# A three-stage image kernel: feature convolution in PSUM, expert routing in two banks, attention keys in tiles of 128

## The chip, the cores and the metric

The kernel runs on one core of a Trainium2 chip, in one launch. The metric is device time in microseconds (us). Five engines work beside each other, each in its own fixed order: PE multiplies matrices, DVE does vector work, ACT does activations and copies, POOL here issues gathers by index, SP issues all other transfers. They wait for each other on semaphores.

## The reference, cut to what matters

The input is 8 images of 56 x 56 tokens with 128 channels. For each image:

- Stage 0, a deformable convolution. The image is projected (x @ w_in) and a depthwise 3 x 3 convolution with batch norm and GELU makes features; from these come, per token, 4 groups x 9 sampling points with offsets and softmax masks:

```
samp = bilinear_sample(img, iy, ix, Hin, Win)
jnp.einsum('nghwpc,nhwgp->nhwgc', samp, mask_sm)
```

  then an output projection, layer norm, residual, a 128-512-128 GELU network, layer norm, residual.
- Stage 1, a group norm and a dense 3 x 3 convolution, added to the image.
- Stage 2, an attention-like part and a gated network of 64 experts whose weights come from HBM.
- Stage 3, self-attention of the normalised tokens of an image with themselves (keys, queries and values are the same 3136 tokens; the softmax is made as exp(score - peak), its sum comes from a column of ones beside the values), then a router that picks 2 of 8 experts per token, all 8 being computed and weighted.

## The kernel before, in words

All 25088 tokens go through stage 0 in 196 tiles of 128 tokens. For a tile, DVE makes 36 index columns, POOL issues 36 gathers (L552), DVE multiplies what came by the weights (L1233, `got`) and sums it (L1235, `samp`), and PE, ACT and DVE do the rest (`backs`). There are two `got` buffers, so POOL may start tile t + 2 only when `samp` of tile t is done:

```
if t >= 2:
    pool.wait_ge(sampled, t - 1)
```

The other stages work per image, on 28 rows of 112 tokens, in 7 chunks of 4 rows (448 tokens). An image enters them when its last tile has left stage 0, so they run beside the gathers of the next image; the last image's run alone, after the last gather (the tail).

The order of every engine's work is written out by hand: generators yield a due time for each piece, and `weave` emits pieces by due time. A gather tile has a period of 45.3 in these units, which are meant as microseconds; they set the order alone, and every engine runs through its order as fast as its waits let it. A piece that waits holds back all that stands behind it on its engine.

The parts that the change touches:

- `feeds`, for images 1 to 7 in the first 1200 us: DVE convolves the padded image in `rows` with 9 taps over all 3136 positions, adding into `wide` (first tap L1147, the others L1145). Both lie in SBUF. ACT makes the features from it (L917), SP stores them and then loads the next image.
- Attention (`score` L691 and L693, `mix` L702, ACT's exp L1077): for each chunk of queries, 28 steps, one per row of 112 keys. A step is 4 products of 448 columns for the scores, an exp, and 4 products of 129 columns with the values, which `token_norm` writes straight into `val` (112 partitions). Scores go round three PSUM banks, PE being three steps ahead of the exp; `mix` adds in banks 3 and 4. At a chunk's end ACT copies the sums (L1085).
- `routes`: chunk j is routed while attention works on chunk j + 1. After the router, 8 products of 512 columns (4 rows x 2 halves of the experts, L886) go to bank 5 one after the other; DVE adds each, weighted, with 4 instructions (L1446) before the next may be written.
- `backs`: x1 is turned on PE, copied by ACT (`x1T`, L953), multiplied (L616), GELU (L957, with a load of its table before and one of the exp table behind, L960), multiplied (L622).

## Time and profile before

| | us |
|---|---|
| median of 3 runs (10376.82 to 10396.78) | 10382.57 |
| the profiled execution | 10379.42 |
| its span, first to last instruction | 10377.6 |
| PE busy | 6483.5 (62%) |
| DVE busy | 6150.8 (59%) |
| ACT busy | 2658.6 (26%) |
| POOL busy | 6840.6 (66%) |

The span is what the profile shows between the first and the last instruction; the execution takes 1.8 us more. In 40 slices of 259 us (busy tenths; PEclk is the granted clock in tenths of 2.4 GHz):

```profile
PE   4444344785558745675567744686558745686688
DVE  5555556656755666566655666666665566556323
POOL 5777777766777577766777677766777677765000
PEclk6656566896779866797778967797769967797889
```

Each image leaves a hump on PE with a high clock (attention) and, at the same place, a dip on POOL. POOL ends in the 37th slice; what follows is the tail of the last image. No engine is busy over two thirds of the span.

### The profile page before, as it was taken

To read this page: it belongs to the slowest core of one execution; us is meant where nothing else is said; L and a number is where in the kernel's file an instruction comes from. 1 tells how busy PE (TensorE), PEld (TensorE's weight loads), DVE (VectorE), ACT (ScalarE), POOL (GpSimd) and SP (SyncE) were. 2 spreads that over 40 slices of the span, in tenths; PEclk is the share of its full clock that TensorE was granted. 3 is DMA by queue.
4 is the path that set the end of the run, shared out by engine and by line. 5 is a ranking of instruction groups with operands and counts; after the bars stand their busy time and mean duration, and the time that the engine had idled before them with its cause. 6 is when DMAs were issued, how large, how long until landed. Compare 5 with 4: busy or idle time off the path is not lost.

```text
span 10377.6 us, 109901 instructions
## 1 busy us (share of the span) xinstructions
PE 6483.5 (62%) x37220; PEld 4661.8 (45%) x37220; DVE 6150.8 (59%) x14211; ACT 2658.6 (26%) x6227; POOL 6840.6 (66%) x7064
## 2 busy tenths in 40 slices
PE   4444344785558745675567744686558745686688
PEld 3333222563346523564336622564336623464366
DVE  5555556656755666566655666666665566556323
ACT  3232211322222212222222212232223212222122
POOL 5777777766777577766777677766777677765000
PEclk6656566896779866797778967797769967797889
DMA  4333325212342125212242124211252124311300
GB/s 140 107 120 113 106 71 179 58 52 66 102 135 57 48 71 173 64 52 67 75 161 57 50 69 158 78 53 51 77 174 58 48 70 138 98 55 46 107 32 5
DMA packets 551227, 893.16 MB, mean 86 GB/s; under 512 B 147056, under 2 KB 275312, under 8 KB 548604
## 3 DMA queue, kind: packets, MB, share of 16 engines
q0 software_dynamic: 225792, 462.87, 15.9%
q1 hardware_dynamic: 324872, 423.25, 12.1%
q8 instruction: 296, 4.85, 0.2%
q14 instruction: 267, 2.19, 0.1%
HBM read 788.29 MB, written 97.26 MB: 85 GB/s over the span
## 4 chain that ended last, share of the span: by engine, by line
POOL 43%; PE 20%; DVE 18%; issue 15%; ACT 3%; DMA 1%; SPq 0%; DVEq 0%; POOLq 0%; ACTq 0%
POOL got L552 43%; PE bank L702 6%; DVE samp L1235 6%; DVE got L1233 4%; PE bank L691 4%; PE bank L886 3%; DVE xt L1446 2%; PE bank L632 2%; PE bank L693 1%; PE bank L562 1%; PE back_bank L616 1%; DMA ring<-in_e_w 0%; DVE st L1258 0%; ACT wide L1077 0%; ACT hT L957 0%
## 5 line engine op out<-in xcount | busy, mean ns | idle before, releaser
L552 POOL DMA_INDIRECT got<-patch_table,idx x7056 | 6835.4, 969 | 2734.9 <-issue 2131.1
L702 PE MATMUL bank<-rows,wide 112*112 112x129 f32 x12544 | 1750.5, 285 | 202.4 <-ACT wide L1077 200.2
L702 PEld LDWEIGHTS bank<-rows,wide 112*112 112x112 f32 x12544 | 1636.5, 185 | 518.0 <-ACT wide L1077 287.4
L1235 DVE TENSOR_REDUCE samp<-got 128x128 f32<-128x4608 f32 x196 | 1550.4, 7910 | 6.8
L1233 DVE TENSOR_TENSOR got<-got,front_bank 128x4608 f32<-128x4608 f32 x196 | 969.7, 4947 | 709.9 <-DMA got<-patch_table,idx 708.6
L691 PE MATMUL bank<-flat 128*112 128x448 f16 x4704 | 1198.1, 364 | 11.9 <-DVE flat L1382 9.6
L1077 ACT ACTIVATE wide<-bank 112x448 f32<-112x448 f32 x1568 | 810.0, 540 | 1259.3 <-PE bank L693 1256.3
L1446 DVE SCALAR_TENSOR_TENSOR xt<-bank,share,xt 112x128 f32<-112x128 f32 x1792 | 627.6, 350 | 700.4 <-PE bank L886 652.6
L886 PE MATMUL bank<-c_r_w,u4T 128*112 128x512 f32 x896 | 578.6, 732 | 482.7 <-DVE xt L1446 321.5
L580 PE MATMUL front_bank<-c_w_om,featT 128*128 128x108 f32 x392 | 113.4, 383 | 943.4 <-issue 600.0
L691 PEld LDWEIGHTS bank<-flat 128*112 128x112 f16 x4704 | 604.9, 135 | 121.4 <-issue 29.1
L1250 DVE TENSOR_TENSOR y<-back_bank,c_b_fc 128x128 f32<-128x128 f32 x196 | 57.1, 291 | 900.8 <-PE back_bank L622 900.3
L693 PE MATMUL bank<-peak,minus 128*112 128x448 bf16 x1568 | 566.4, 361 | 0.0
L580 PEld LDWEIGHTS front_bank<-c_w_om,featT 128*128 128x128 f32 x392 | 87.8, 263 | 1030.2 <-issue 1023.8
L948 ACT COPY sampT<-back_bank 128x128 f32<-128x128 f32 x196 | 51.4, 262 | 1707.4 <-PE back_bank L605 1707.4
L886 PEld LDWEIGHTS bank<-c_r_w,u4T 128*112 128x112 f32 x896 | 155.5, 203 | 641.5 <-DVE xt L1446 457.2
L632 PE MATMUL bank<-rows,fused 128*128 128x448 f32 x1008 | 423.2, 577 | 4.9 <-DVE rows L1308 4.9
L605 PE MATMUL back_bank<-c_ident,samp 128*128 128x128 f32 x196 | 77.6, 396 | 554.0 <-DVE samp L1235 553.9
L593 PE MATMUL bank<-c_w_in,flat 128*128 128x128 f32 x1792 | 353.3, 360 | 75.8 <-ACT hb L902 60.1
L593 PEld LDWEIGHTS bank<-c_w_in,flat 128*128 128x128 f32 x1792 | 313.7, 263 | 121.7 <-ACT hb L902 72.7
L616 PE MATMUL back_bank<-x1T,c_w_fc 128*128 128x128 f32 x1568 | 301.3, 352 | 51.3 <-ACT x1T L953 51.3
L622 PE MATMUL back_bank<-c_w_fc,hT 128*128 128x128 f32 x1568 | 272.0, 328 | 86.5 <-ACT hT L957 86.3
(226 smaller groups left out, 9120.3 us busy)
## 6 DMA issues: line engine op xcount, KB each, us to landing
ring<-in_e_w SPq DMA_DIRECT2D x1024, 256.0 KB
got<-patch_table,idx POOLq DMA_INDIRECT x7056
patch_table<-ring SPq DMA_DIRECT2D x224, 256.0 KB, 2.2
rows<-in_xT SPq DMA_DIRECT2D x8, 1822.0 KB, 9.7
features<-sel SPq DMA_DIRECT2D x8, 1568.0 KB, 5.8
featT<-features SPq DMA_DIRECT2D x196, 64.0 KB
xin<-in_x SPq DMA_DIRECT2D x196, 64.0 KB
x_dram<-x SPq DMA_DIRECT2D x196, 64.0 KB
```

The lines of the kernel that those rows point to most:

```text
L552: pool.indirect_dma_start(got[:, t % 2, k], None, table, bass.IndirectOffsetOnAxis(ap=idx[:, t % 3, k:k + 1], axis=0))\
L593: nc.tensor.matmul(out[:, k * C:(k + 1) * C], stage[:, i % 4, step:step + P], cst["w_in"][:], start=(k == 0), stop=False, skip_group_check ...
L616: mm = nc.tensor.matmul(back_bank[:, j * P:(j + 1) * P], cst["w_fc1"][:, j * P:(j + 1) * P], x1T[:], start=True, stop=True)
L632: mm = nc.tensor.matmul(bank[j % 2][:, 0:CT], fused[:, k, :], grows[:, r:r + CROWS, k % 3:k % 3 + W], start=(k == 0), stop=(k == 8))
L691: nc.tensor.matmul(bank[g % 3][0:TT, 0:CT], a[:, t * TT:(t + 1) * TT], b[:, j * CT:(j + 1) * CT], start=(a is b), stop=False)
L693: nc.tensor.matmul(bank[g % 3][0:TT, 0:CT], minus1[:], peak[:, j * CT:(j + 1) * CT], start=False, stop=True).then_inc(score_ready.sem, 1)
L702: mm = nc.tensor.matmul(bank[3 + a // 2][0:TT, (a % 2) * V1:(a % 2 + 1) * V1], E[:, g % 4, a * TT:(a + 1) * TT], val[:, t, :], start=(t == ...
L886: nc.tensor.matmul(bank[5][0:TT, 0:4 * C], u4T[:, a * TT:(a + 1) * TT], cst["r_w"][:, k * 4 * C:(k + 1) * 4 * C], start=True, stop=True)\
L1077: S.activation(E[:, g % 4], bank[g % 3][0:TT, 0:CT], ACT.Exp).then_inc(E_ready.sem, 1)
L1233: V.tensor_tensor(v, v, w, ALU.mult).then_inc(weighted, 1)
L1235: V.tensor_reduce(samp[:].rearrange("p (g c) -> p g c", g=GROUPS), got[:, s].rearrange("p (g k) (q c) -> p g c (k q)", g=GROUPS, q=4), AX. ...
L1446: ins = V.scalar_tensor_tensor(x, bank[5][0:TT, e * C:(e + 1) * C], share[:, a, 4 * k + e:4 * k + e + 1], x, ALU.mult, ALU.add)
```

## The change

Four things are changed together.

1. The feature convolution of images 1 to 7 is done in 7 chunks of 448 positions. Each chunk has its 9 taps, which add in a PSUM bank (4 and 5 by turns); ACT copies the chunk to `wide`. The due times of the 63 taps are 1.6 apart, those of the 9 before were 11 apart.
2. Routing uses banks 5 and 2 by turns. Product i now waits for the additions of product i - 2; its due time is 3.4 earlier. Bank 2 is taken from the scores, which go round banks 0 and 1, PE being two steps ahead.
3. Key tiles hold 128 tokens: 25 tiles (the last of 64) in place of 28. A chunk's due length goes from 66 to 71, so a step's from 2.36 to 2.84. DVE writes the normalised rows to `un`, and SP puts them into the 128-row tiles of `val` by 7 transfers per chunk, 49 per image, inside SBUF. DVE waits for the transfers of chunk j - 2 before it writes chunk j to `un`, PE for all of them before attention.
4. In `backs`, the first product of the small network and the GELU are due 0.6 and 2 earlier, and the GELU table is asked for right behind the copy of `x1T`.

```diff
-STEPS = CHUNKS * IT
+KT = -(-HW // P)
+STEPS = CHUNKS * KT
...
-        self.tap = 11.0 if n else 3.4
-        self.feat = self.begin + 9.3 * self.tap + (4 if n else 2)
+        self.tap = 1.6 if n else 3.4
+        self.feat = self.begin + (64 * self.tap + 4 if n else 9.3 * self.tap + 2)
...
-        self.chunk = 66.0
-        self.step = self.chunk / IT
+        self.chunk = 71.0
+        self.step = self.chunk / KT
+def key_rows(t):
+    return min(P, HW - t * P)
+def key_parts(j):
+    parts = []
+    for a in range(CH):
+        tok, end = (j * CH + a) * TT, (j * CH + a + 1) * TT
+        while tok < end:
+            count = min(end, (tok // P + 1) * P) - tok
+            parts.append((a, tok - (j * CH + a) * TT, tok // P, tok % P, count))
+            tok += count
+    return parts
+def key_pieces(s, j):
+    return sum(len(key_parts(i)) for i in range(s, j, 2))
...
-        val = rows[0:TT, 0:IT * V1].rearrange("p (a c) -> p a c", a=IT)
+        val = rows[:, 0:KT * V1].rearrange("p (a c) -> p a c", a=KT)
...
-        E = wide[0:TT, 0:4 * CT].rearrange("p (s t) -> p s t", s=4)
+        E = wide[:, 0:4 * CT].rearrange("p (s t) -> p s t", s=4)
...
-                            sp.wait_ge(conv_done, n)
+                            sp.wait_ge(conv_done, 1 + (n - 1) * CHUNKS)
...
+                            yield at.scatter + 9 * j + 4.5
+                            u3_ready.wait(sp, n, j + 1)
+                            for a, row, tile, key, count in key_parts(j):
+                                sp.dma_start(val[key:key + count, tile, 0:C], un[row:row + count, j % 2, a, :])\
+                                    .then_inc(val_landed[j % 2].sem, 16)
+                        for j in range(CHUNKS):
...
-                        yield now + 20
+                        yield now + 19.4
...
-                    j, t = divmod(g, IT)
-                    if g >= 3:
-                        E_ready.wait(pe, n, g - 2)
+                    j, t = divmod(g, KT)
+                    keys, k = slice(t * P, t * P + key_rows(t)), key_rows(t)
+                    out = bank[g % 2][0:k, 0:CT]
+                    if g >= 2:
+                        E_ready.wait(pe, n, g - 1)
-                        nc.tensor.matmul(bank[g % 3][0:TT, 0:CT], a[:, t * TT:(t + 1) * TT],
-                                         b[:, j * CT:(j + 1) * CT], start=(a is b), stop=False)
-                    nc.tensor.matmul(bank[g % 3][0:TT, 0:CT], minus1[:], peak[:, j * CT:(j + 1) * CT],
+                        nc.tensor.matmul(out, a[:, keys], b[:, j * CT:(j + 1) * CT], start=(a is b), stop=False)
+                    nc.tensor.matmul(out, minus1[:, 0:k], peak[:, j * CT:(j + 1) * CT],
-                    j, t = divmod(g, IT)
+                    j, t = divmod(g, KT)
+                    k = key_rows(t)
-                                              E[:, g % 4, a * TT:(a + 1) * TT], val[:, t, :],
-                                              start=(t == 0 and a % 2 == 0), stop=(t == IT - 1), skip_group_check=True)
+                                              E[0:k, g % 4, a * TT:(a + 1) * TT], val[0:k, t, :],
+                                              start=(t == 0 and a % 2 == 0), stop=(t == KT - 1), skip_group_check=True)
...
-                            turn(lambda a: cols(2 + j % 2, a), lambda a: val[:, j * CH + a, 0:C], TT)\
+                            turn(lambda a: cols(2 + j % 2, a), lambda a: un[:, j % 2, a, :], TT)\
...
+                        for s in range(2):
+                            val_landed[s].wait(pe, n, 16 * key_pieces(s, CHUNKS))
-                        for g in range(3):
+                        for g in range(2):
-                            if g + 3 < STEPS:
-                                score(n, g + 3)
+                            if g + 2 < STEPS:
+                                score(n, g + 2)
...
-                                yield now + 29 + 3.4 * i
+                                yield now + 29 + 3.4 * max(i - 1, 0)
-                                else:
-                                    expert_read.wait(pe, n, j * 2 * CH + i)
-                                nc.tensor.matmul(bank[5][0:TT, 0:4 * C], u4T[:, a * TT:(a + 1) * TT],
+                                elif i >= 2:
+                                    expert_read.wait(pe, n, j * 2 * CH + i - 1)
+                                nc.tensor.matmul(bank[5 - 3 * (i % 2)][0:TT, 0:4 * C], u4T[:, a * TT:(a + 1) * TT],
...
+                    def copy_conv(n, j):
+                        act.wait_ge(conv_done, 2 + (n - 1) * CHUNKS + j)
+                        S.copy(wide[:, j * CT:(j + 1) * CT], bank[4 + j % 2][:, 0:CT]).then_inc(conv_copied, 1)
-                        act.wait_ge(conv_done, n + 1)
+                        if n == 0:
+                            act.wait_ge(conv_done, 1)
+                        else:
+                            act.wait_ge(conv_copied, n * CHUNKS)
...
+                        if n:
+                            steps += [(at.begin + at.tap * (9 * j + 9.5), copy_conv, j) for j in range(CHUNKS)]
...
-                        yield now + 19.5
+                        yield now + 19.3
-                        yield now + 21.5
+                        S.preload_act_table_set("gelu_and_others")
+                        yield now + 19.5
...
-                            S.activation(E[:, g % 4], bank[g % 3][0:TT, 0:CT], ACT.Exp).then_inc(E_ready.sem, 1)
-                            if g % IT == IT - 1:
-                                j = g // IT
+                            k = key_rows(g % KT)
+                            S.activation(E[0:k, g % 4], bank[g % 2][0:k, 0:CT], ACT.Exp).then_inc(E_ready.sem, 1)
+                            if g % KT == KT - 1:
+                                j = g // KT
...
+                    def taps(k, r, rows):
+                        return (irows[:, r + k // 3:r + k // 3 + rows, k % 3:k % 3 + W], cst["dw_w"][:, k:k + 1])
-                        for k in range(9):
-                            yield at.begin + at.tap * k
-                            if k == 0:
-                                dve.wait_ge(image_landed, 16 * (n + 1))
-                                if n:
-                                    dve.wait_ge(feat_made, n)
-                            view = irows[:, k // 3:k // 3 + H, k % 3:k % 3 + W]
-                            tap = cst["dw_w"][:, k:k + 1]
-                            if k:
-                                dve.wait_ge(conv_step, n * 8 + k)
-                                ins = V.scalar_tensor_tensor(conv3, view, tap, conv3, ALU.mult, ALU.add)
-                            else:
-                                ins = V.tensor_scalar(conv3, view, tap, None, ALU.mult)
-                            ins.then_inc(conv_step if k < 8 else conv_done, 1)
+                        if n == 0:
...
+                        else:
+                            for j in range(CHUNKS):
+                                g = (n - 1) * CHUNKS + j
+                                acc = bank[4 + j % 2][:, 0:CT].rearrange("p (h w) -> p h w", w=W)
+                                for k in range(9):
+                                    yield at.begin + at.tap * (9 * j + k)
+                                    if j == k == 0:
+                                        dve.wait_ge(image_landed, 16 * (n + 1))
+                                    view, tap = taps(k, j * CROWS, CROWS)
+                                    if k:
+                                        dve.wait_ge(conv_step, 8 * g + 8 + k)
+                                        ins = V.scalar_tensor_tensor(acc, view, tap, acc, ALU.mult, ALU.add)
+                                    else:
+                                        if g >= 2:
+                                            dve.wait_ge(conv_copied, g - 1)
+                                        ins = V.tensor_scalar(acc, view, tap, None, ALU.mult)
+                                    ins.then_inc(conv_step if k < 8 else conv_done, 1)
...
-                                token_norm(n, j, 2 * CHUNKS + j + 1, lambda a: val[:, j * CH + a, 0:C], u3_ready)
+                                if j >= 2:
+                                    u3_turned.wait(dve, n, j - 1)
+                                    val_landed[j % 2].wait(dve, n, 16 * key_pieces(j % 2, j))
+                                token_norm(n, j, 2 * CHUNKS + j + 1, lambda a: un[:, j % 2, a, :], u3_ready)
...
-                                    ins = V.scalar_tensor_tensor(x, bank[5][0:TT, e * C:(e + 1) * C],
+                                    ins = V.scalar_tensor_tensor(x, bank[5 - 3 * (i % 2)][0:TT, e * C:(e + 1) * C],
```

PE, in the middle of the routing of a chunk (image 0, chunk 1): `c_r_w,u4T` is the experts' product, `rows,wide` are the values' products, `flat` and `peak,minus1` the scores. Before:

```order
L886 MATMUL bank5<-c_r_w,u4T 112x512 [waits expert_read]
L702 MATMUL bank3<-rows,wide 112x129 [waits E_ready]
L702 MATMUL bank3<-rows,wide 112x129
L702 MATMUL bank4<-rows,wide 112x129 x2
L691 MATMUL bank1<-flat 112x448 [waits E_ready]
L691 MATMUL bank1<-flat 112x448 x2
L693 MATMUL bank1<-peak,minus1 112x448
L622 MATMUL back_bank<-c_w_fc2,hT 128x128 [waits hT_ready]
L622 MATMUL back_bank<-c_w_fc2,hT 128x128 x3
L886 MATMUL bank5<-c_r_w,u4T 112x512 [waits expert_read]
L702 MATMUL bank3<-rows,wide 112x129 [waits E_ready]
```

Now:

```order
L920 MATMUL bank5<-c_r_w,u4T 112x512 [waits expert_read]
L734 MATMUL bank3<-rows,wide 112x129 [waits E_ready]
L734 MATMUL bank3<-rows,wide 112x129
L734 MATMUL bank4<-rows,wide 112x129 x2
L723 MATMUL bank0<-flat 128x448 [waits E_ready]
L723 MATMUL bank0<-flat 128x448 x2
L724 MATMUL bank0<-peak,minus1 128x448
L920 MATMUL bank2<-c_r_w,u4T 112x512 [waits expert_read]
```

Each expert product goes to the other bank than the one before it, the scores to two banks, and one attention step stands between two expert products, where there was one or there were two.

DVE, in the feeding of image 1, between the two layer norms of a tile (`y` is the tile). Before:

```order
L1145 SCALAR_TENSOR_TENSOR wide<-rows,c_dw_w,wide 128x3136 [waits conv_step]
L1219 TENSOR_SCALAR y<-y,mv,rs 128x128 [waits std_ready]
L1220 TENSOR_TENSOR y<-y,g1 128x128 [waits back_step]
L1221 TENSOR_TENSOR y<-y,b1 128x128 [waits back_step]
L1222 TENSOR_TENSOR x1<-y,xin 128x128 [waits back_step]
L1250 TENSOR_TENSOR y<-back_bank,c_b_fc2 128x128 [waits x1_ready,m_ready]
```

Now:

```order
L1206 SCALAR_TENSOR_TENSOR bank5<-rows,c_dw_w,bank5 128x448 [waits conv_step]
L1282 TENSOR_SCALAR y<-y,mv,rs 128x128 [waits std_ready]
L1283 TENSOR_TENSOR y<-y,g1 128x128 [waits back_step]
L1284 TENSOR_TENSOR y<-y,b1 128x128 [waits back_step]
L1285 TENSOR_TENSOR x1<-y,xin 128x128 [waits back_step]
L1206 SCALAR_TENSOR_TENSOR bank5<-rows,c_dw_w,bank5 128x448 [waits conv_step] x4
L1210 TENSOR_SCALAR bank4<-rows,c_dw_w 128x448 [waits conv_copied]
```

One tap over 3136 positions has become several taps over 448, spread among the tile's pieces.

SP, behind the experts' weights of image 0 (`ring`): new are the transfers of a chunk's values (`rows<-un`), in 7 pieces. `featT` is the features' load for a later tile.

```order
L522 DMA ring<-in_e_w2 128x512 [waits w_used] x2
L551 DMA rows<-un 112x128 [waits u3_ready]
L551 DMA rows<-un 16x128
L551 DMA rows<-un 96x128
L551 DMA rows<-un 32x128
L551 DMA rows<-un 80x128
L551 DMA rows<-un 48x128
L551 DMA rows<-un 64x128
L457 DMA featT<-features 128x128 [waits feat_stored,om_ready]
```

The first transfer of a chunk waits until its rows are normalised, and the features' load stands behind it.

## Rows read from the trace of the kernel before

**Rows 1.** Waits of the whole run: engine, line, released by: us, times, longest.
```profile
POOL got L552 <- DVE samp L1235: 535.6, 59, 13.4
```

**Rows 2.** Groups on POOL, 0 to 1200 us (count; busy, mean ns; idle, releasers).
```profile
L552 POOL DMA_INDIRECT got<-patch_table,idx x778 | 891.5, 1146 | 303.4 <-issue 236.8 <-DMA patch_table<-ring 66.6
```

**Rows 3.** The same group, 2100 to 2560 us.
```profile
L552 POOL DMA_INDIRECT got<-patch_table,idx x310 | 293.1, 946 | 168.6 <-issue 92.3 <-DVE samp L1235 76.3
```

**Rows 4.** Timeline of POOL, 131 to 138 us (start, length, [idle before]).
```profile
132.43 0.94 POOL L552 DMA_INDIRECT got<-patch_table,idx  x1 [0.30 <-issue]
133.67 3.34 POOL L552 DMA_INDIRECT got<-patch_table,idx  x1 [0.30 <-issue]
```

**Rows 5.** Timeline of DVE over the same time.
```profile
132.73 3.46 DVE L1145 SCALAR_TENSOR_TENSOR wide<-rows,c_dw_w,wide 128x3136 f32<-128x3136 f32 x1
```

**Rows 6.** Groups by form, whole run, DVE.
```profile
L1145 DVE SCALAR_TENSOR_TENSOR wide<-rows,c_dw_w,wide 128x3136 f32<-128x3136 f32 x64 | 222.5, 3476 | 0.5
...
L1382 DVE TENSOR_TENSOR flat<-bank,flat 128x448 f16<-128x448 f32 x56 | 34.4, 613 | 1.6 <-ACT flat L1067 1.6
...
L1446 DVE SCALAR_TENSOR_TENSOR xt<-bank,share,xt 112x128 f32<-112x128 f32 x1792 | 627.6, 350 | 700.4 <-PE bank L886 652.6 <-issue 0.2
```

**Rows 7.** Timeline of DVE, 2161 to 2290 us, the gathered tiles alone.
```profile
2161.78 4.96 DVE L1233 TENSOR_TENSOR got<-got,front_bank 128x4608 f32<-128x4608 f32 x1
...
2218.37 4.95 DVE L1233 TENSOR_TENSOR got<-got,front_bank 128x4608 f32<-128x4608 f32 x1
```

**Rows 8.** Timeline of POOL, 2163 to 2176 us.
```profile
2175.36 0.94 POOL L552 DMA_INDIRECT got<-patch_table,idx  x1 [11.38 <-DVE samp L1235]
```

**Rows 9.** Timeline of PE, 2160 to 2208 us.
```profile
2176.08 2.05 PE L886 MATMUL bank<-c_r_w,u4T 128*112 128x512 f32 x2 [9.89 <-DVE xt L1446]
...
2200.44 1.16 PE L622 MATMUL back_bank<-c_w_fc,hT 128*128 128x128 f32 x8 [2.43 <-ACT hT L957]
```

**Rows 10.** Waits of DVE, 2100 to 2560 us.
```profile
DVE xt L1446 <- PE bank L886: 56.6, 27, 5.2
```

**Rows 11.** Waits of PE, 2100 to 2560 us.
```profile
PE bank L886 <- DVE xt L1446: 33.1, 11, 10.2
...
PE bank L702 <- ACT wide L1077: 13.4, 13, 5.7
```

**Rows 12.** Timeline of ACT: two chunk ends, six chunks apart.
```profile
1940.47 0.65 ACT L1085 COPY mixed<-bank 112x258 f32<-112x258 f32 x2 [3.62 <-PE bank L702]
...
2436.76 0.65 ACT L1085 COPY mixed<-bank 112x258 f32<-112x258 f32 x2 [1.67 <-PE bank L702]
```

**Rows 13.** Groups on DVE, 1941.5 to 2437 us.
```profile
L1235 DVE TENSOR_REDUCE samp<-got 128x128 f32<-128x4608 f32 x9 | 71.2, 7912 | 0.3
```

**Rows 14.** Timeline of PE in the tail, 9935 to 10063 us.
```profile
9935.55 1.04 PE L702 MATMUL bank<-rows,wide 112*112 112x129 f32 x8
...
9937.19 1.04 PE L702 MATMUL bank<-rows,wide 112*112 112x129 f32 x8
...
10003.68 1.11 PE L886 MATMUL bank<-c_r_w,u4T 128*112 128x512 f32 x2 [0.78 <-DVE xt L1437]
...
10061.93 1.11 PE L886 MATMUL bank<-c_r_w,u4T 128*112 128x512 f32 x2 [0.78 <-DVE xt L1437]
```

**Rows 15.** Timeline of PE, the last chunk's experts.
```profile
10345.09 2.05 PE L886 MATMUL bank<-c_r_w,u4T 128*112 128x512 f32 x2 [0.78 <-DVE xt L1437]
10348.82 2.05 PE L886 MATMUL bank<-c_r_w,u4T 128*112 128x512 f32 x2 [1.68 <-DVE xt L1446]
```

**Rows 16.** One line's transfers: the output's store.
```profile
L526 SPq DMA_DIRECT2D out_dram<-xt x56: 317/339/434, 2025.0 to 10374.8; - x56
...
DMA to landing us min/median/max: 2.2/2.5/4.9
```

**Rows 17.** Windows: busy us (count) by engine, PEclk, DMA share, GB/s.
```profile
0.00:1200.00 1200.00, 541.89 (x2474) 415.11 (x2474) 682.21 (x874) 372.01 (x967) 896.06 (x786) 0.63 0.37 119
2100.00:2560.00 460.00, 312.02 (x1805) 237.56 (x1804) 288.93 (x731) 116.21 (x270) 291.70 (x310) 0.81 0.19 54
```

15 lines of the change are left out of this document (14 added, 1 removed).

## The prediction

> **What bounds the kernel now.** I read the waits of POOL first, since its gathers run through most of the span. A gather takes 0.94 us and the next starts 1.25 us after it [rows 4], so a tile of 36 costs 45.0 us and 196 tiles 8820 us. Two things are added. First, POOL stood 535.6 us, in 59 waits, for `samp` of two tiles before [rows 1]. Second, a gather took 1146 ns on average in the first 1200 us, 946 ns in an attention stretch [rows 2, 3]: 0.200 x 778 = 156 us. With the start's 66.6 us [rows 2] these make up nearly all of the time to the end of the gathers. The tail of the last image follows it, with POOL idle.
>
> The long gathers: one took 3.34 us from 133.67 on, while a tap over 3136 positions ran on DVE from 132.73 to 136.19 [rows 4, 5]. It ended when the gather's own work could follow the tap. In the attention stretch DVE was busy 289 of 460 us [rows 17], with instructions that read one operand in PSUM among them (L1446, 0.35 us each [rows 6]), and gathers kept 946 ns.
>
> The waits for `samp`: DVE took up tiles at 2161.78 and 2218.37 [rows 7], 56.6 us apart, not 45.0. POOL stood 11.38 us before a tile [rows 8]. DVE itself waited for the experts' products, 56.6 us in 460 [rows 10], and PE for DVE's additions, 33.1 us in the same time [rows 11]: with one bank the two go by turns, and when DVE is away for a tile (4.96 [rows 7] + 7.91 [rows 13] = 12.9 us), PE stands, 9.89 us in one case, and comes back with a product of 2.05 us that takes 1.11 at the high clock [rows 9, 14].
>
> So the attention stretch is worth a sum of its own. In the tail, without tiles, a chunk takes 10061.93 - 10003.68 = 58.25 us [rows 14]. Beside gathers six chunks took 2436.76 - 1940.47 = 496.3 us [rows 12], with 9 tiles in them [rows 13]. A tile thus costs the stage h = (496.3 - 6 x 58.25) / 9 = 16.3 us. Due times put 66 / 45.3 = 1.457 tiles in a chunk, so a tile's period is 58.25 / 1.457 + 16.3 = 56.3 us, as seen. DVE may fall 45.0 - 12.9 = 32 us behind before POOL waits. Over 462 / 45.3 = 10.2 tiles the sum gives 10.2 x 11.3 - 32 - 11.3 = 72 us of waiting per image; the stretch of image 0 has 76.3 [rows 3], seven images 535.6. The formula holds, so I use it for the changed kernel.
>
> **Feature convolution: -150 us.** Of 72 taps, 9 belong to image 0 and end before the gathers. Of the other 63, 56 are the long form (3.48 us [rows 6]), and stretch a gather by 3.34 - 0.94 = 2.4 us: 134 us; the 7 first taps are bounded by the same 2.4, 17 us; together 151, beside the 156 found above. The new taps read one operand in SBUF and add in PSUM. Bounds: all 156 us come back, or, if only the length of DVE's instructions counts, none do. I take 150, since PSUM-fed instructions left the gathers at 946 ns.
>
> The Trainium skill ("SBUF — State Buffer", Who interferes with whom) says that a DVE instruction with two SBUF inputs contends only with a GpSimd instruction that reads SBUF, and infers that making descriptors needs the write side. By that the taps would not have held the gathers at all and this part would be worth 0. Rows 4 and 5 show the opposite, so the trace decides. The same section says that DVE with one SBUF input, outside its 2-port modes, doesn't contend; by that the whole 156 us come back.
>
> What it costs DVE: a tap over 448 positions by the nearest row is 0.61 us (L1382 [rows 6]), by its share of a long tap 3.48 / 7 = 0.50; I take 0.65 with the wait for the tap before. 63 x 0.65 = 41 us per image, for at most 9 x 3.48 = 31 before, within 63 x 1.6 = 101 due us: 0.41. The rest of DVE's work there is (682 - 8 x 31) / 1200 = 0.36 [rows 17], 0.41 at the faster pace. Together 0.82, so the 32 us of slack hide it. ACT's 7 copies of about 0.55 us and SP's earlier wait cost nothing, as neither is near its bound.
>
> **Attention beside gathers: 535.6 to 77 us of waiting, -459 us.** A step costs PE 9937.19 - 9935.55 = 1.64 us at the high clock [rows 14], its columns don't change with 128 keys, so a chunk without tiles is 58.25 - 3 x 1.64 = 53.3 us. Due times now put 71 / 45.3 = 1.567 tiles in it: the period is 53.3 / 1.567 + h = 34.0 + h, over 497 / 45.3 = 11 tiles.
>
> What h becomes is the largest unknown. Two banks let DVE be 3.4 due us further ahead of PE, so that PE's stop under a tile is shorter by up to that. They don't remove the stop: PE's product i waits for additions that are due 1.9 before it, as before. And this counts while experts are due, 24 of 71 due us: 3.4 / 3 = 1.1. The GELU's earlier place can spare up to the 2.43 us that PE stood for it [rows 9]. Against that PE is two steps ahead of the exp, not three: its waits for the exp are 13.4 us in 460 [rows 11], 1.6 a tile, and may double. In 7 places an exp of the router now falls between the early table load and the GELU, with two more loads each; that is within the same doubt. Bounds: 3.0 less (all of the lead, waits for the exp as now) and 2 more (16.3 + 2 = 18.3). I take 1.0 less, h = 15.3: period 49.3, waits 11 x 4.3 - 32 - 4.3 = 11 us per image, 77 in seven. At h = 13.3 they are 0, at 16.3 they are 11 x 5.3 - 37 = 21 an image, 147; at 18.3 they are 11 x 7.3 - 39 = 41, 287. From h = 13.9 on, period 47.9, POOL stands again.
>
> **Tail: -46 us.** 21 steps less: 21 x 1.64 = 34.4 us. The last chunk's experts run alone, 10348.82 - 10345.09 = 3.73 us each [rows 15], of which 1.68 is PE's wait for DVE. With two banks two of them share one such loop: 8 x 3.73 / 2 = 14.9 us less, I take 14. Against that PE waits for the values' last transfers: 7 issues of 0.34 us and a landing of 2.5 us, the nearest row being a store [rows 16], less what the squares and the peak take anyway: 2.4 us lost, between 0 and 4.9. In the other images this is within DVE's slack. Bound above: 51, with the small waits before experts; and 19 more if DVE enters the tail without a lag.
>
> **Sum.** 10379.4 - 150 - 459 - 46 = 9724 us, against the profiled execution's own time. The median of the runs is 3 us higher, which is inside their spread.
>
> **The rivals.**
> 1. Lockstep stays: h is 16.3 to 18.3, since DVE's absence stops PE just as before and the shorter run ahead of the exp eats the rest. For it: the waits' distance in due times is unchanged, and a tile still takes 12.9 us out of DVE's order. Against it: less work per period. It gives 147 to 287 us of waiting, so 9794 to 9934 us.
> 2. The clock. PE's clock was 0.81 with PE busy 68%, and 0.63 with 45% [rows 17]. PE will have 3.3 steps less per period. If it falls to the low level more often, a step costs up to 1.64 us more; three such steps a period are 4.9 us, h = 20.2, 11 x 9.2 - 41 = 60 an image, 420 in all: 10067 us. The Trainium skill ("TensorE: Matmul & The Clock Gate", HAM oscillation) has PE fall back after idle gaps; the product of 2.05 us behind 9.89 us of idle agrees. Against it: fewer and shorter gaps, not more.
> 3. The taps still hold the gathers (length alone counts): 9724 + 150 = 9874 us.
> 4. Slower than before: with two score banks the exp gets into the step's own loop. 1400 steps in all; the gain of 655 us is gone once each costs 655 / 1400 = 0.47 us more, and at 0.6 us the time is 10379 + 0.13 x 1400 = 10560 us. Against it: with three banks PE waited for the exp 13 times in 460 us [rows 11], in which it did some 170 steps, so it has room.
>
> **How the numbers follow.** Forecast (waiting below 147 us, gathers freed) 0.58; lockstep 0.25; clock 0.07; taps 0.07; slower 0.02; the rest, a gain lost in some other way, 0.01. The low end is 156 + 536 + 51 = 743 less, 9636; I set 9630. The high end reaches past lockstep and the taps' case to 9980. Faster by over 0.2% (about what a measurement of this kernel tells from no change) 0.97, within it 0.01, slower 0.02.
>
> **What would show it.** The group of gathers in the first 1200 us near 946 ns instead of 1146: the taps. POOL's waits for `samp` near 77 us: attention; tiles taken up 49 us apart there, and DVE's waits for the experts' products gone. A tail chunk of 53.3 us, and the last experts 1.9 us apart. It is wrong if POOL waits over 200 us, if gathers stay long while taps run, or if PE waits for the exp in most steps.

## The result and the profile after

The changed kernel takes 10015.8 us (median of 4 runs, 10008.8 to 10022.3) against 10379.7 us of the kernel before (10371.5 to 10396.8): a ratio of 0.965, 95% interval 0.963 to 0.966. It is faster, as forecast, but by 364 us in place of 656, and the time lies above the range of 9630 to 9980. The profiled execution took 10022.3 us with a span of 10020.5.

The span is 357 us shorter. The gathers' own length, POOL's waits for `samp`, and the time from the last gather's end to the end of the span (the tail) share it out:

| us | before | after | difference | predicted |
|---|---|---|---|---|
| gathers, their own length | 6835.4 | 6693.1 | -142 | -150 |
| POOL's waits for `samp` | 535.6 | 349.5 | -186 | -459 |
| tail | 801.6 | 774.7 | -27 | -46 |

So the middle row holds nearly the whole miss: 273 of 292 us. The row that answers to [rows 1], then the gathers of the first 1200 us [rows 2] (count; busy, mean ns; idle):

```profile
POOL got L582 <- DVE samp L1298: 349.5, 61, 15.0
```

```profile
L582 POOL DMA_INDIRECT got<-patch_table,idx x903 | 855.2, 947 | 339.7 <-issue 275.0 <-DMA patch_table<-ring 64.7
```

A gather takes 947 ns there, where it took 1146. The timeline shows why, DVE above and POOL below: three taps of 448 positions run beside gathers of the ordinary length (start, length). Before, a tap stretched one to 3.34 us [rows 4, 5].

```profile
220.41 2.12 DVE L1206 SCALAR_TENSOR_TENSOR bank<-rows,c_dw_w,bank 128x448 f32<-128x448 f32 x3
```

```profile
220.74 0.95 POOL L582 DMA_INDIRECT got<-patch_table,idx  x1 [0.30 <-issue]
221.99 0.95 POOL L582 DMA_INDIRECT got<-patch_table,idx  x1 [0.30 <-issue]
```

The waits of DVE and PE over the whole run say what became of the attention stage (us, times, longest). The kernel before:

```profile
DVE y L1250 <- PE back_bank L622: 900.3, 170, 11.3
DVE xt L1446 <- PE bank L886: 652.6, 317, 5.2
...
PE bank L702 <- ACT wide L1077: 200.2, 162, 6.4
```

And after:

```profile
DVE y L1313 <- PE back_bank L652: 1168.8, 182, 13.1
DVE xt L1512 <- PE bank L920: 256.4, 168, 3.9
...
PE bank L734 <- ACT wide L1122: 448.2, 239, 6.9
```

The second routing bank did its work: DVE's waits for the experts' products fell by 396 us. But two others grew. PE waits 248 us more for exps, and DVE waits 268 us more for the last product of the tile's small network (L652). The place where this happens is the same in each tile. Between the first and the seventh chunk end of images 0 to 6 there are 70 tiles' GELUs, and in all 70 PE stood for an exp between the start of the GELU and the last product, 3.14 us on average (1.4 to 6.0). In the kernel before it did so in 34 of 63, 1.01 us on average. ACT, after the copy of `x1T`, near the end of image 0's attention (start, length, [idle <- released by]):

```profile
2281.72 0.27 ACT L996 COPY x1T<-back_bank 128x128 f32<-128x128 f32 x1 [2.09 <-PE back_bank L642]
2282.01 1.28 ACT L997 ACT_TABLE_LOAD   x1
2283.30 1.14 ACT L1001 ACTIVATE hT<-back_bank,c_b_fc 128x128 f32<-128x128 f32 x4
2284.46 1.28 ACT L1004 ACT_TABLE_LOAD   x1
2285.76 0.98 ACT L1122 ACTIVATE wide<-bank 128x448 f32<-128x448 f32 x2
```

PE and DVE over the same time:

```profile
2282.04 1.16 PE L646 MATMUL back_bank<-x1T,c_w_fc 128*128 128x128 f32 x8 [0.35 <-ACT x1T L996]
2286.35 1.40 PE L734 MATMUL bank<-rows,wide 128*112 128x129 f32 x8 [3.15 <-ACT wide L1122]
2287.68 1.33 PE L723 MATMUL bank<-flat 128*64 128x448 f16 x3
2288.80 0.58 PE L724 MATMUL bank<-peak,minus 128*64 128x448 bf16 x1
2289.32 1.71 PE L652 MATMUL back_bank<-c_w_fc,hT 128*128 128x128 f32 x8
```

```profile
2291.06 0.29 DVE L1313 TENSOR_TENSOR y<-back_bank,c_b_fc 128x128 f32<-128x128 f32 x1 [10.50 <-PE back_bank L652]
```

To be seen: the GELU is done at 2284.44, but the product that uses it (L652) starts at 2289.32. It stands behind a step of attention in PE's order, that step waits 3.15 us for an exp, and the exp stands behind the GELU and a table load in ACT's order. DVE stands 10.50 us with everything behind it. PE's granted clock in six chunks (1799 to 2295) is 0.89, against 0.90 before (1941 to 2437), so the clock is not the reason.

### The profile page after: what moved, and what is told of

The parts are those of the page before. It is cut to its first block, busy times and chain, and to the rows that moved or that the text cites. A ratio compares the mean times of both kernels' runs of the same rounds, so it can differ in the third digit from the quotient of the medians.

```text
span 10020.5 us, 106413 instructions
## 1 busy us (share of the span) xinstructions
PE 6304.1 (63%) x35204; PEld 4308.3 (43%) x35204; DVE 6232.4 (62%) x14589; ACT 2642.4 (26%) x6122; POOL 6698.4 (67%) x7064
## 4 chain that ended last, share of the span: by engine, by line
POOL 41%; DVE 20%; PE 19%; issue 15%; ACT 4%; DMA 1%; SPq 0%; DVEq 0%; POOLq 0%; ACTq 0%
POOL got L582 41%; DVE samp L1298 7%; PE bank L734 5%; DVE got L1296 5%; PE bank L723 3%; PE bank L662 3%; PE bank L920 3%; DVE xt L1512 1%; PE bank L724 1%; PE back_bank L652 1%; PE bank L592 1%; ACT L997 1%; ACT L1004 1%; DVE st L1321 1%; ACT hT L1001 0%
## 5 line engine op out<-in xcount | busy, mean ns | idle before, releaser
L582 POOL DMA_INDIRECT got<-patch_table,idx x7056 | 6693.1, 949 | 2546.9 <-issue 2131.4
L734 PE MATMUL bank<-rows,wide 128*112 128x129 f32 (+1 forms) x11200 | 1610.7, 290 | 449.3 <-ACT wide L1122 448.2
L734 PEld LDWEIGHTS bank<-rows,wide 128*112 128x112 f32 (+1 forms) x11200 | 1476.2, 188 | 799.1 <-ACT wide L1122 558.4
L1298 DVE TENSOR_REDUCE samp<-got 128x128 f32<-128x4608 f32 x196 | 1554.6, 7931 | 6.7
L1122 ACT ACTIVATE wide<-bank 128x448 f32<-128x448 f32 (+1 forms) x1400 | 740.5, 541 | 1430.3 <-PE bank L724 1427.3
L723 PE MATMUL bank<-flat 128*128 128x448 f16 (+1 forms) x4200 | 1099.6, 373 | 14.6 <-DVE flat L1448 12.2
L1512 DVE SCALAR_TENSOR_TENSOR xt<-bank,share,xt 112x128 f32<-112x128 f32 x1792 | 626.7, 350 | 308.3 <-PE bank L920 256.4
L920 PE MATMUL bank<-c_r_w,u4T 128*112 128x512 f32 x896 | 538.3, 700 | 321.4 <-DVE xt L1512 186.3
L724 PE MATMUL bank<-peak,minus 128*128 128x448 bf16 (+1 forms) x1400 | 517.4, 370 | 0.0
L723 PEld LDWEIGHTS bank<-flat 128*128 128x128 f16 (+1 forms) x4200 | 423.0, 103 | 201.4 <-issue 52.4
L646 PEld LDWEIGHTS back_bank<-x1T,c_w_fc 128*128 128x128 f32 x1568 | 264.1, 255 | 127.6 <-ACT x1T L996 126.3
```

The lines of the kernel that those rows point to most:

```text
L582: pool.indirect_dma_start(got[:, t % 2, k], None, table, bass.IndirectOffsetOnAxis(ap=idx[:, t % 3, k:k + 1], axis=0))\
L646: mm = nc.tensor.matmul(back_bank[:, j * P:(j + 1) * P], cst["w_fc1"][:, j * P:(j + 1) * P], x1T[:], start=True, stop=True)
L723: nc.tensor.matmul(out, a[:, keys], b[:, j * CT:(j + 1) * CT], start=(a is b), stop=False)
L724: nc.tensor.matmul(out, minus1[:, 0:k], peak[:, j * CT:(j + 1) * CT], start=False, stop=True).then_inc(score_ready.sem, 1)
L734: mm = nc.tensor.matmul(bank[3 + a // 2][0:TT, (a % 2) * V1:(a % 2 + 1) * V1], E[0:k, g % 4, a * TT:(a + 1) * TT], val[0:k, t, :], start=( ...
L920: nc.tensor.matmul(bank[5 - 3 * (i % 2)][0:TT, 0:4 * C], u4T[:, a * TT:(a + 1) * TT], cst["r_w"][:, k * 4 * C:(k + 1) * 4 * C], start=True ...
```

## The experiments

The range behind a time is that of its 4 runs; a ratio is against the kernel before on the same chip, with its 95% interval. Where a run is set against the changed kernel or another run, the two can be from different chips; the kernel before took 10375 to 10380 us (medians) beside all of them. The kernels are named by what they leave or change.

**Theory A** (held first): two score banks let ACT's stops reach PE; the shorter run ahead of the exp costs what the second routing bank gives. **Rival B**: the lead matters little and h grew for another reason. **Rival C**: part 4, GELU due earlier and the early table request, is what costs.

**1. Convolution alone.** The kernel before with part 1 of the change.

> The kernel before with the feature convolution in PSUM alone (part 1). If PSUM-fed taps leave POOL's descriptor work alone: the gathers' busy time falls by about 142 us, as it did in the whole change (6835 to 6693), POOL's waits for samp stay near 536 us, and the time is 10380 - 142 = about 10238 us. If part of the gathers' gain came from the other parts (gathers in the attention stretch), less than 100 us falls. If the 63 short taps load DVE so that POOL waits more in feeding, the waits rise above 560.

10216.0 us (10212.4 to 10223.4), ratio 0.984 (0.983 to 0.986), 162 us less. Gathers 6688.5 us, POOL's waits 529.0: the first expectation, and 22 us below its 10238. The 63 short taps of an image take 43 us of DVE (0.69 us each), the 9 long ones took 31, and POOL doesn't see it.

**2. One routing bank, three score banks**, the rest as changed:

```diff
-                    out = bank[g % 2][0:k, 0:CT]
+                    out = bank[g % 3][0:k, 0:CT]
-                        for g in range(2):
+                        for g in range(3):
...
-                                yield now + 29 + 3.4 * max(i - 1, 0)
+                                yield now + 29 + 3.4 * i
-                                nc.tensor.matmul(bank[5 - 3 * (i % 2)][0:TT, 0:4 * C], ...
+                                nc.tensor.matmul(bank[5][0:TT, 0:4 * C], ...
```

> The changed kernel with part 2 undone: routing in bank 5 alone at the old due times, scores on three banks, PE three steps ahead of the exp. Theory A (the two-step lead makes PE stand for ACT: its waits of the values' product for the exp rose from 200 to 448 us, and DVE then waits for the tile's last product, 900 to 1169 us): those waits go back to about 200 and 900, h falls back to 16.3 or 17, waits for samp to about 150 to 200 us, time 9820 to 9870, faster than the changed kernel. Theory B (routing in two banks gives at least what the shorter lead costs, h grew for another reason): PE's and DVE's waits at the experts come back (253 to 650 us) and the time is the same or up to 100 us longer, 10016 to 10120.

10268.1 us (10260.6 to 10272.7), 252 us slower than the changed kernel, beyond both expectations. Theory A falls: with PE three steps ahead its waits for the exp are the same (447.4 against 448.2 us), and POOL waits 568.1 us. What two score banks cost by themselves is not shown, since the second routing bank is one of the three.

**3. Part 4 undone.**

```diff
-                        yield now + 19.4
+                        yield now + 20
...
-                        yield now + 19.3
+                        yield now + 19.5
                         act.wait_ge(x1_turned, t + 1)
...
-                        S.preload_act_table_set("gelu_and_others")
-                        yield now + 19.5
+                        yield now + 21.5
```

> The changed kernel with part 4 undone: first product of the small network, copy of x1T and GELU at their old due times, no early request of the GELU table. Theory A: the GELU's place matters little against the lead; the time is within 40 us of 10016, rather longer. Theory C (the earlier GELU holds ACT in its order before the exps are written, and the seven router exps between table and GELU load tables twice more): waits for samp fall from 350 by over 80 us and the time is below 9940.

9791.0 us (9784.9 to 9794.6), 225 us faster than the changed kernel; POOL's waits 133.4 us. Rival C holds.

**4. Chunk 75.** `self.chunk = 75.0` in place of 71.0.

> The changed kernel with a chunk's due length of 75 in place of 71, so that 1.656 tiles stand in a chunk instead of 1.567. If a tile costs the attention stage a fixed time h (here about 18 us) the period of a tile falls from 34.0 + h to 32.2 + h = 50.2 us, over 11.6 tiles of an image: waits fall from 350 us by about 100, time about 9915 us. If the stretches' length is set by the order and not by a fixed h (h itself grows with more tiles between steps), the time stays within 30 us of 10016.

9965.3 us (9961.2 to 9969.8): 50 us less, half of what a fixed h gives, and not where it was expected. POOL's waits fell by 10 us only (339.3), the gathers' own length by 18 and the tail by 24, where a chunk took 51.5 us in place of 53.9.

For C two reasons were left. **D**: it is the order. GELU ahead of an exp puts PE's last product behind a step that waits for that exp. **E**: the early table request itself.

**5. No early request**, due times as changed (one line less).

> The changed kernel without the early request of the GELU table, all due times as changed. Theory D (what costs the 225 us of part 4 is the order: GELU stands ahead of an exp that PE needs, so PE's last product of the small network stands behind a step that waits for that exp): the order of exps is the same, only the doubled loads at seven router exps go, the time falls by at most 30 us, 9985 to 10016. Theory E (the early load itself costs, as it keeps ACT from an exp and is loaded twice at times): the time falls to near 9791, by over 150 us.

9994.1 us (9993.5 to 9999.5): 22 us. E explains a tenth.

**6. GELU alone back at 21.5**, no request; the product and the copy stay at 19.4 and 19.3.

> The changed kernel with the GELU alone back at its old due time of 21.5 and no early table request; the first product (19.4) and the copy (19.3) stay where the change put them. Theory D: an exp is written ahead of the GELU again, DVE's wait for the tile's last product falls from 1169 to about 1025 us, and the time is 9791 within 25 us. Theory E: the same time too, so that e5 tells D and E apart. If the product's earlier place was what cost, the time stays above 9950.

9786.3 us (9784.8 to 9794.3), POOL's waits 129.4. The GELU's place alone is worth 208 us (from run 5). The same place in a tile as shown above, ACT first, then PE, then DVE:

```profile
2254.77 0.27 ACT L996 COPY x1T<-back_bank 128x128 f32<-128x128 f32 x1 [2.09 <-PE back_bank L642]
2254.93 0.55 ACT L1121 ACTIVATE wide<-bank 128x448 f32<-128x448 f32 x1
2255.50 1.28 ACT L1000 ACT_TABLE_LOAD   x1
2256.80 1.14 ACT L1000 ACTIVATE hT<-back_bank,c_b_fc 128x128 f32<-128x128 f32 x4
```

```profile
2256.09 1.04 PE L734 MATMUL bank<-rows,wide 128*112 128x129 f32 x8
2257.06 0.76 PE L723 MATMUL bank<-flat 128*64 128x448 f16 x3
2257.65 0.35 PE L724 MATMUL bank<-peak,minus 128*64 128x448 bf16 x1
2257.99 1.16 PE L652 MATMUL back_bank<-c_w_fc,hT 128*128 128x128 f32 x8
```

```profile
2259.19 0.29 DVE L1312 TENSOR_TENSOR y<-back_bank,c_b_fc 128x128 f32<-128x128 f32 x1 [5.58 <-PE back_bank L652]
```

One exp (2254.93) goes ahead of the GELU and costs it 0.55 us. PE does its step while ACT is at the GELU, the last product starts at 2257.99, right when its input is there, and DVE waits 5.58 us, not 10.50.

**7. Parts 2 and 4 undone** (the edits of 2 and 3 together).

> Parts 2 and 4 both undone: convolution in PSUM, key tiles of 128, chunk 71, three score banks, routing in bank 5, old GELU order. With h = 16.8 as before, a period is 34.0 + 16.8 = 50.8 us, the waits for samp 11 x 5.5 - 32 - 5.5 = 23 an image, 161 us in all, time about 9850; two banks for routing are then worth 60 us. If the GELU's place cost 225 us with two score banks alone, the time is near that of the run with one routing bank and the new GELU place, 10268, and above 10150. If it costs the same with three score banks, 10268 - 225 = 10043.

10003.1 us (9994.7 to 10017.8), POOL's waits 311.9. Part 4 costs 265 us with three score banks and 225 with two, so the number of banks isn't what makes it cost. Two routing banks (with the scores on two) are worth 212 us here and 252 in run 2. The first expectation, of 9850, missed by 150 us; the third, 10043, by 40.

**8. Part 4 undone and chunk 75.**

> The changed kernel with the old GELU order and a chunk's due length of 75. With h = 15.1 the period falls from 49.1 to 47.3 us: 11.6 x 2.3 - 32 is below nothing, so the attention stretch adds no wait; of 133 us some 60 or more go, time 9700 to 9735. If the waits come from other stretches (a gain of 50 us alone was seen with the new GELU order) it is 9740 to 9790.

9835.3 us (9828.1 to 9844.4): 44 us slower than run 3, outside both expectations. The formula with a fixed h has its limit here. In run 3 a chunk of image 0 with two tiles' small networks in it took 78 to 85 us and one with a single tile 71; here two took 80 to 94. So what a tile costs is not fixed. That it depends on where in the chunk, and so beside which piece of routing, the tile falls is the likely reason and was not taken apart.

**9. Exps 2.0 earlier**, GELU and request left where the change put them:

```diff
-                            yield at.attend + at.step * g + 0.5
+                            yield at.attend + at.step * g - 1.5
```

> The changed kernel, GELU and table request where the change put them, but ACT's exps of attention due 2.0 earlier (step - 1.5 in place of + 0.5); PE's order is untouched. Theory D (what costs is how many exps that PE's order asks for before the last product of the small network are written behind the GELU): that number falls from 3.5 / 2.84 = 1.2 to 1.5 / 2.84 = 0.5, as with the GELU at 21.5, so DVE's wait for that product falls from 1169 to about 1025 and the time to 9790 to 9840. If the GELU's distance to x1T costs by itself (ACT standing for the product), it stays above 9950.

9682.4 us (9676.5 to 9684.4), ratio 0.933 (0.932 to 0.935): 333 us faster than the changed kernel by one number, and faster than the forecast. The waits of the whole run:

```profile
POOL got L582 <- DVE samp L1298: 31.1, 25, 4.0
```

```profile
DVE y L1313 <- PE back_bank L652: 887.2, 175, 10.5
```

```profile
PE bank L734 <- ACT wide L1122: 104.9, 111, 5.5
```

The direction is D's, the size is more than D gave (9790 to 9840). DVE's wait for the last product fell further than expected (887.2, not 1025 us); PE's waits for the exp fell to a quarter, more than in run 6 (288.1 us), so the exps were late at other places too. The same stretch of ACT shows the GELU still right behind the copy and the request, and two exps behind it. But two exps in a row stand ahead of the copy, where the changed kernel has one, so that PE has its step's exp in hand and isn't held:

```profile
2238.89 0.96 ACT L1122 ACTIVATE wide<-bank 128x448 f32<-128x448 f32 x2
2241.51 0.27 ACT L996 COPY x1T<-back_bank 128x128 f32<-128x128 f32 x1 [1.66 <-PE back_bank L642]
2241.79 1.28 ACT L997 ACT_TABLE_LOAD   x1
2243.09 1.14 ACT L1001 ACTIVATE hT<-back_bank,c_b_fc 128x128 f32<-128x128 f32 x4
2244.25 1.28 ACT L1004 ACT_TABLE_LOAD   x1
2245.54 0.96 ACT L1122 ACTIVATE wide<-bank 128x448 f32<-128x448 f32 x2
```

**10. DVE's addition at 28** in place of 25, on run 6 (root at 29.5, norm at 30.5, store at 32.5 instead of 26.5, 27.5 and 31).

> The run with the GELU alone at its old place, and DVE's addition behind the last product due at 28 in place of 25 (root 29.5, norm 30.5, store 32.5). DVE stood 993 us for this product, some 5 us a tile, with experts' additions behind it in its order. If DVE's order bounds the attention stretch, one expert's additions (1.4 us) and more slip in ahead of the wait, it falls below 700 us, waits for samp fall from 129 to 60 or less, time 9710 to 9740. If PE bounds it there, the wait only moves to DVE's other places and the time stays within 20 us of 9786.

9760.6 us (9755.6 to 9764.4). DVE's wait fell from 992.5 to 768.4 us, POOL's from 129.4 to 102.1: 26 us, a gain between the two expectations, and neither wait came down to what the first one gave.

**11. Both**: run 10 with the exps 2.0 earlier.

> As the one with the addition at 28, and the exps due 2.0 earlier as well: then no exp that PE needs before the last product stands behind the GELU (its due 21.5 against exps up to 21.0). If theory D holds also below 0.5 exps, another 0.5 of a stop of about 3 us a tile goes, some 1.5 x 60 tiles = 90 us of slack, of which what POOL still waits can be gained: 9680 to 9720. Otherwise equal to the run before within 20 us.

9667.3 us (9662.3 to 9669.0), ratio 0.932 (0.930 to 0.933), 93 us less than run 10, and below the range expected. The fastest, though run 16 can't be told from it.

**12. Addition at 31** (root at 32.2, norm at 32.7, store at 32.9).

> The same as with the addition at 28, but at 31 (root 32.2, norm 32.7, store 32.9). If the wait for the product is what counts it goes almost whole (5.6 us after the norm of x1, two more exps' time), and the time is 10 to 40 us below the run with 28; if the later end of a tile delays an image's entry into its other stages, or collides with the corner weights behind it, it is equal or longer.

9794.3 us (9789.5 to 9801.6), 34 us slower than with 28, although DVE's wait for the product fell to 391.1 us. A wait that gets smaller is no gain where the work behind it gets late: DVE's waits moved to the experts' products (333.2 us against 288.1) and the norm's (`y` for ACT's `rs`, 261.1 against 142.2), and POOL's waits rose from 102.1 to 130.3.

Then it was still open whether the loss goes with the number of exps, and whether before had it.

**13. Exps 1.0 earlier** (step - 0.5) on the changed kernel.

> The changed kernel with the exps 1.0 due earlier (step - 0.5). The number of exps between the GELU and the small network's last product in PE's order is 1.23 in the changed kernel, 0.53 with exps 2.0 earlier; here (2.5 / 2.84) 0.88. If the loss goes with that number, DVE's wait for the last product is about half way (1169 and 887, so 1030), waits for samp near 180, time 9830 to 9870. If what helped was another thing, such as the exp ahead of the sums' copies at a chunk's end or PE never finding an exp missing, the time jumps and is within 30 us of 9682 or of 10016.

9838.0 us (9836.0 to 9841.1), POOL's waits 183.3, DVE's for the last product 1026.6: half way, as D has it.

**14. Run 2 with the exps 2.0 earlier** (three score banks, one routing bank).

> Three score banks, routing in bank 5 alone, GELU where the change put it, and the exps 2.0 earlier; without the last it took 10268. If the exps' place is the cause whatever the banks, it gains as much as the changed kernel did, 334 us less what one routing bank holds back: 9930 to 9990. If two score banks were needed for the loss, it gains under 60 us.

9901.1 us (9887.6 to 9915.7): 367 us less than run 2, and 29 below the range expected. The cause doesn't need two score banks. Against run 9, routing in two banks is worth 219 us.

**15. The kernel before, exps 1.6 earlier**, its only edit (step - 1.1).

> The kernel before with one edit: exps 1.6 due earlier (step - 1.1 in place of + 0.5). Between its GELU at 21.5 and the last product at 23.5 stood 1.5 / 2.36 = 0.64 exps, now none. If before had the same loss at half the size, DVE's wait for the last product falls from 900 to 750 or less, waits for samp from 536 to 350 to 450 and the time to 10190 to 10290. If the loss came only with the change (GELU ahead of an exp), the time stays within 30 us of 10379.

10260.9 us (10259.4 to 10264.3), ratio 0.989 (0.988 to 0.991): 114 us less. POOL's waits fell to 404.5 us; DVE's for the last product fell to 841.6 only, not to 750. PE stood for an exp between GELU and last product in none of 63 tiles, where it had in 34. So the kernel before had a smaller form of the same loss.

**16. GELU at 21.5 and exps 2.0 earlier.**

> The changed kernel with the GELU at 21.5, no early table request, and the exps 2.0 earlier; DVE's addition at its place of 25. No exp that PE needs stands behind the GELU. If GELU place and exps' place are one cause, and POOL waits only 31 us with the exps alone, there is little left: 9655 to 9685, at most 25 us below 9682. If they add (231 and 334 us), POOL's waits are used up all the same, so the chunks must be shorter (below 84.8 for the last) while the time gains under 30 us.

9669.0 us (9661.2 to 9672.6), 13 us below run 9, with 20.1 us of POOL's waits left. Since those are nearly used up, the time alone can't show whether the two add, but the chunks can: six of them (mean of images 0 to 6) took 501.0 us in the changed kernel, 468.8 with the GELU late, 453.9 with the exps early and 449.4 with both, where the sum of the two gains would give 421.7. They don't add: in the main they remove the same stops.

The table goes by how many exps, in due times, are written behind the GELU though PE's order asks for them before the last product. That product is due at 23.5, 4.0 behind the changed kernel's GELU, and an exp 0.5 ahead of the step that uses it, so it is 3.5 us of due time at 2.84 a step. "Stops" are the tiles, of the 70 above, in which PE stood for an exp between the GELU's start and the last product, with the mean over all 70.

| GELU due | exps moved by | exps between | stops, mean us | time, us | POOL's waits, us |
|---|---|---|---|---|---|
| 19.5 | 0 (changed) | 3.5 / 2.84 = 1.23 | 70, 3.14 | 10015.8 | 349.5 |
| 19.5 | -1.0 (13) | 0.88 | 42, 1.80 | 9838.0 | 183.3 |
| 19.5 | -2.0 (9) | 0.53 | 14, 0.30 | 9682.4 | 31.1 |
| 21.5 | 0 (6) | 0.53 | 28, 0.77 | 9786.3 | 129.4 |
| 21.5 | -2.0 (16) | 0 | 0, 0 | 9669.0 | 20.1 |

For either place of the GELU the time falls with the number, but runs 9 and 6 have the same and differ by 104 us. Part of that is fewer stops, and part comes from exps that are ready at other places: in the tail, where no GELU stands, a chunk took 52.4 us in run 9 and 53.9 in run 6, and PE's waits for the exp in six chunks 1.9 us against 8.2. It was not taken apart which of ACT's other pieces (roots, copies, the sums at a chunk's end) held them.

## Why the prediction was wrong

**Feature convolution, -150: right.** -142 in the trace, -162 by run 1. The taps took 0.69 us, predicted 0.65, and were hidden. The case that taps still hold the gathers is refuted by the rows at 220 us. The prediction reads one thing too strongly, that rows 4 and 5 show the opposite of what it cites: a gather reads its index column (`idx`) in SBUF, and against such an instruction the cited rule allows the hold. The last section comes back to this.

**Attention beside gathers, -459: wrong, -186 came.** The step that failed is h, what a tile costs the attention stage: "The GELU's earlier place can spare up to the 2.43 us that PE stood for it", with the doubt about the exp set at 1.6 a tile. Over six chunks the rows that answer to [rows 12] are 495.7 us apart:

```profile
1798.55 0.65 ACT L1130 COPY mixed<-bank 112x258 f32<-112x258 f32 x2 [2.57 <-PE bank L734]
...
2294.22 0.65 ACT L1130 COPY mixed<-bank 112x258 f32<-112x258 f32 x2 [1.22 <-PE bank L734]
```

A chunk without tiles takes 53.9 us in the tail (predicted 53.3). Due times put 6 x 71 / 45.3 = 9.4 tiles in six chunks, so h = (495.7 - 6 x 53.9) / 9.4 = 18.3 us, the upper bound of the prediction, not 15.3; with the 9 tiles that are there, which is how the prediction came to its 16.3, it is 19.1, beyond the bound. In run 6 the six chunks took 468.0 us, h = 15.4; in run 3 465.2, h = 15.1. The distance of two tiles in these stretches (DVE's products with `got`, mean) needs no such count: 55.9 us before, 52.0 in the changed kernel, 48.8 in runs 3 and 6, where 49.3 was predicted. So the terms of h but one were about right together, and the GELU's earlier place has the other sign: +3 us a tile instead of up to -2.43. PE's stops of 3.14 us a tile, 0.68 in run 3, are most of it. I read the 2.43 us as PE's price and looked at the GELU alone. What decided was what ACT does not do while it is at the GELU, and who waits behind PE's wait. With h = 18.3 the prediction's formula gives 287 us of waits (349.5 seen), with 15.3 it gives 77 (129.4 seen in run 6). It is 52 to 63 us short at both, for it covers the attention stretches alone: from 100 us ahead of an image's first chunk end to 60 us behind its last, POOL waits 294.3 and 80.9 us. The prediction had checked the formula against all 535.6 us of the kernel before, of which 53 lie outside these stretches, too. (Its h = 13.9, from which on POOL stands again, leaves out the formula's last term; with it it is 14.2.)

With part 4 undone (run 3) the kernel takes 9791 us, inside the range and 67 us above the forecast. So one small part with the wrong sign put the time outside the range. Of the prediction's own signs of being wrong one came, POOL waiting over 200 us. DVE's waits for the experts' products were to be gone and fell to 256.4 us only.

The note on seven places with two more table loads was right in kind: run 5 gives 22 us for the whole request.

**Tail, -46, -27 came: the work fell by 45, a lag took 18 back.** From the first step of attention to the last chunk's copy 397.8 became 367.2 us (-30.6), from there to the end 50.4 became 35.8 (-14.6, predicted 14). Two experts share a loop in the rows that answer to [rows 15], 1.54 us apart each in place of 3.73 for one, and 1.9 predicted. A product takes 1.11 us there in place of 2.05, as the granted clock is 0.83 (10005 to 10014) where it was 0.50 (10344 to 10353):

```profile
10010.06 1.11 PE L920 MATMUL bank<-c_r_w,u4T 128*112 128x512 f32 x2 [0.68 <-DVE xt L1512]
10011.60 1.11 PE L920 MATMUL bank<-c_r_w,u4T 128*112 128x512 f32 x2 [0.43 <-DVE xt L1512]
```

Yet attention began 371.7 us after the last gather, not 353.4. The last image's first transposition came 73.9 us after the last gather, not 57.5, with routing of image 6 left over, and PE waited 2.38 us for the values' transfers (predicted 2.4). The lag was named as a possible gain and came as a loss.

**Rivals.** Lockstep (0.25) ends at h = 18.3, where the trace is, but its time ends at 9934 and its reason is refuted: DVE's waits for the experts fell by 396 us and two banks were worth 212 to 252 us. The clock: refuted, 0.89 to 0.90. Slower by two score banks: refuted by the time itself and by runs 2 and 14 (the window in which it counts some 170 steps holds 118). What happened, a loss in ACT's order, was in none of them but the rest of 0.01, and part 4 had no case of its own.

Taken apart: convolution 10378 to 10216 (-162, run 1), key tiles with chunk 71 to 10003 (-213, run 7), two banks to 9791 (-212, run 3), part 4 back to 10016 (+225). Key tiles and chunk length were not taken apart from each other.

## What to carry to other kernels

An engine whose order is fixed charges a piece not for its length but for what stands behind it: before you move a long piece (a GELU with two table loads, 3.7 us) forward, list which results written behind it another engine needs before the result of the piece itself. Producers that others need in every step belong as early as their inputs allow; one number, exps due 2.0 earlier, was worth 333 us here, nearly as much as the 364 that the whole change had brought. Give each small part of a change its own term with both signs: the part that looked smallest cost 225 us.

## What the runs showed of the hardware

DVE instructions of 0.69 us that read one operand in SBUF and one in PSUM left the gathers alone: of 218 that started during such a tap none took over 0.95 us. Those of 3.46 us with both inputs in SBUF stretched a gather to 3.34 us [rows 4, 5]. The traces hold what separates place from length. The sum over `got` (L1298) has one input in SBUF and takes 7.9 us, and 1044 gathers that started during it took at most 0.96 us:

```profile
212.63 7.86 DVE L1298 TENSOR_REDUCE samp<-got 128x128 f32<-128x4608 f32 x1
```

```profile
216.99 0.95 POOL L582 DMA_INDIRECT got<-patch_table,idx  x1 [0.30 <-issue]
```

A short instruction with both inputs in SBUF (L1354 of the kernel before, 0.62 us each) does stretch a gather that starts during it, by less:

```profile
2782.43 1.15 DVE L1354 TENSOR_TENSOR sel<-wide,sel 128x448 f32<-128x448 f32 x2
```

```profile
2783.09 1.30 POOL L552 DMA_INDIRECT got<-patch_table,idx  x1 [0.30 <-issue]
```

So it is the place of the two inputs that holds a gather, and the length only bounds for how long. One form with a single tensor input does it too: TENSOR_SCALAR of 128x448 from `rows` to `rows` (0.5 us), with gathers of up to 1.35 us. The Trainium skill ("SBUF — State Buffer", Who interferes with whom) says that DVE with one SBUF input, outside its 2-port modes, doesn't contend, which the 0.95 us agree with, and that with two it contends with a GpSimd instruction that reads SBUF. A gather reads its indices there, so the 3.34 us agree with this; whether making descriptors by itself is held, which the section infers it is not, no run here tells. An activation table load took 1.28 us each time. The early request as a whole, with the two more loads at each of 7 router exps, cost 22 us (run 5). Key tiles of 128 rows did not lengthen a step: 8 products of values took 1.04 us as before.
